# The attention front runs one row further ahead, with five slots for stacks and values

### Which function is being tuned?

```python
x_diff = concat([0, xt[:, 1:] - xt[:, :-1]])
x_emb = einsum('btc,dc->btd', x_diff, W_ve) + b_ve
h = einsum('btd,ed->bte', (ewma(x_emb) + flip(ewma(flip(x_emb)))) * 0.5, W_lin) + b_lin
# attention, on layernorm(h)
q, k, v = split(einsum('bsh,oh->bso', x, w_qkv))            # 8 heads of 16
attn = einsum('bhqd,bhkd->bhqk', q, k) / sqrt(16)
attn = softmax(attn + where(pos <= 0, pos * log(0.9), 0))
h = h + einsum('bsh,oh->bso', einsum('bhqk,bhkd->bqhd', attn, v), w_out) + b_out
# experts, on layernorm(h): gates by pooled tokens, top 2 of 8 for a row
h = h + einsum('ebso,be->bso', gelu(gelu(x @ w1 + b1) @ w2 + b2), g)
```

### What does the change do?

Every stage of the front moves one row ahead: the parts and values are now those of row i+4. The ring has five slots and the scratch four rows. The pipeline starts one iteration earlier. The fetch of a row's stacks moves from the end of the iteration in which its parts went out to the start of the next one in SyncE's order.

```diff
-RING = 4
+RING = 5
+SCRATCH = 4
...
     def slot(self):
-        return self.u % RING
+        return (self.first + self.u) % RING
...
-    for i in range(-3, B + 2):
+    for i in range(-4, B + 2):
...
-    return row.first * (16 * each // RING) + 16 * each * (row.u // RING + 1)
+    return 16 * each * ((row.first + row.u) // RING + 1)
...
-        scratch = [nc.dram_tensor(f"scratch{i}", (4, D, T), BF16, kind="Internal").ap() for i in range(2)]
+        scratch = [nc.dram_tensor(f"scratch{i}", (4, D, T), BF16, kind="Internal").ap() for i in range(SCRATCH)]
...
             # SyncE
             def iteration(i):
-                ahead, new, nxt, done = i.plus(4), i.plus(3), i.plus(1), i.plus(-2)
+                ahead, new, late, nxt, done = (i.plus(k) for k in (5, 4, 3, 1, -2))
                 begins = begins_group(ahead) and ahead.group > 0
+                if late.exists:
+                    stack(late)
                 if begins:
                     normed_out(ahead.group)
                 if new.exists:
                     parts_out(new)
                 if nxt.exists:
                     max_rows(nxt)
                 if begins:
                     normed_rows(ahead.group)
-                if new.exists:
-                    stack(new)
...
             # GpSimd
-                scan, ahead, here, done = i.plus(6), i.plus(5), i.plus(4), i.plus(-2)
+                scan, ahead, here, done = (i.plus(k) for k in (7, 6, 5, -2))
             # ScalarE
-                ahead, new, nxt, old, done = i.plus(5), i.plus(3), i.plus(1), i.plus(-1), i.plus(-2)
+                ahead, new, nxt, old, done = (i.plus(k) for k in (6, 4, 1, -1, -2))
             # VectorE
-                scan, ahead, new, mid, nxt, old, done = (i.plus(k) for k in (6, 5, 3, 2, 1, -1, -2))
+                scan, ahead, new, mid, nxt, old, done = (i.plus(k) for k in (7, 6, 4, 2, 1, -1, -2))
             # TensorE, with the waits in qk, values, turn_max, turn_to_tokens and turn_norm2 moved by one row too
-                ahead, new, mid, nxt, old, done = (i.plus(k) for k in (5, 3, 2, 1, -1, -2))
+                ahead, new, mid, nxt, old, done = (i.plus(k) for k in (6, 4, 2, 1, -1, -2))
```

More of the change, by code:

```diff
@@ L329, in parts_out @@
                 sp.wait_ge(s_qkl, row.count())
-                sp.dma_start(scratch[row.u % 2].rearrange("g p t -> p g t"), parts[:]).then_inc(s_parts[row.slot], 16)
+                sp.dma_start(scratch[row.u % SCRATCH].rearrange("g p t -> p g t"), parts[:]).then_inc(s_parts[row.slot], 16)
             def stack(row):
@@ L336, in stack @@
                     sp.dma_start(stacks[to * HD:(to + n) * HD, row.slot, which, :, :],
-                                 scratch[row.u % 2][first:first + n].rearrange("g (d h) t -> g d (h t)", d=HD)
+                                 scratch[row.u % SCRATCH][first:first + n].rearrange("g (d h) t -> g d (h t)", d=HD)
                                  ).then_inc(s_stack[row.slot], 16)
@@ L863, in qk @@
                     pe.wait_ge(s_xqr[row.group % 2], 80 * (row.group // 2 + 1))
-                if row.after(6):
-                    pe.wait_ge(s_x2l, row.plus(-6).count())
+                if row.after(7):
+                    pe.wait_ge(s_x2l, row.plus(-7).count())
                 elif row.after(1):
@@ L873, in values @@
             def values(row):
-                if row.after(5):
-                    pe.wait_ge(s_h2, row.plus(-5).count())
+                if row.after(6):
+                    pe.wait_ge(s_h2, row.plus(-6).count())
                 elif row.after(1):
@@ L905, in turn_max @@
                     pe.wait_ge(s_mr, row.plus(-1).count())
-                ahead, past = row.plus(4), row.plus(3)
+                ahead, past = row.plus(5), row.plus(4)
                 if begins_group(ahead):
@@ L945, in turn_to_tokens @@
             def turn_to_tokens(row):
-                if row.plus(4).exists:
-                    pe.wait_ge(s_vsb, row.plus(4).count())
+                if row.plus(5).exists:
+                    pe.wait_ge(s_vsb, row.plus(5).count())
                 else:
@@ L972, in turn_norm2 @@
             def turn_norm2(row):
-                if row.plus(5).exists:
-                    pe.wait_ge(s_qkl, row.plus(5).count())
+                if row.plus(6).exists:
+                    pe.wait_ge(s_qkl, row.plus(6).count())
                 pe.wait_ge(s_xn2, row.count(NT))
```

### What does the profiler show before the change?

How to read it: one execution, slowest core, us unless ns; L and a number is a source line. 1 busy time by engine, 2 the same in 40 slices (tenths; PEclk the granted TensorE clock), 3 DMA queues, 4 the chain that set the end, 5 groups by cost and what they waited for, 6 DMA issues and landing times. The chain is left out here.

```text
span 1113.6 us, 29533 instructions
## 1 busy us (share of the span) xinstructions
PE 1012.6 (91%) x10088; PEld 827.0 (74%) x10088; DVE 874.6 (79%) x1978; ACT 756.5 (68%) x1841; POOL 185.4 (17%) x322
## 2 busy tenths in 40 slices
PE   2389999999999999999999999959999999999997
PEld 1267777777777777777777777738888888888886
DVE  3568878878868878878878868538888888888886
ACT  2247777777767777777677767727777777777775
POOL 3024124124224124124124212000000000000000
PEclk8579999999989999999999989959999999999999
DMA  2333433433432433433433432100111111111111
GB/s 59 84 87 93 118 101 96 117 104 96 120 102 84 118 109 88 120 105 86 116 109 93 120 97 74 34 28 23 48 49 48 49 49 49 49 49 48 48 48 38
DMA packets 108028, 87.76 MB, mean 79 GB/s; under 512 B 57568, under 2 KB 100584, under 8 KB 107888
## 3 DMA queue, kind: packets, MB, share of 16 engines
q1 hardware_dynamic: 107888, 85.88, 28.3%
HBM read 46.42 MB, written 38.91 MB: 77 GB/s over the span
## 5 line engine op out<-in xcount | busy, mean ns | idle before, releaser
L735 DVE TENSOR_REDUCE mx<-ps_s 125x2 f32<-125x500 f32 x512 | 335.1, 672 | 124.1 <-PE ps_s L898 121.8
L575 ACT ACTIVATE pt<-ps_st 125x500 f32<-125x500 f32 x512 | 296.7, 596 | 128.2 <-PE ps_st L923 125.9
L898 PE MATMUL ps_s<-stacks 96*125 96x250 bf16 x1024 | 203.9, 282 | 49.1 <-DMA stacks<-scratch 39.3
L1126 ACT ACTIVATE hid<-ps_h,b_sel 128x250 f32<-128x250 f32 x512 | 198.1, 470 | 60.1 <-PE ps_h L1266 59.6
L921 PE MATMUL ps_st<-stacks 100*125 100x250 bf16 x1024 | 235.9, 283 | 0.6 <-ACT pt L575 0.3
L923 PE MATMUL ps_st<-diag,identb 125*125 125x125 bf16 x1024 | 200.6, 221 | 0.0
L1266 PE MATMUL ps_h<-xt_all,ws 128*128 128x250 bf16 x1536 | 186.8, 271 | 0.0
L1276 PE MATMUL ps_e<-hid_h,ws 128*128 128x250 bf16 x1024 | 185.1, 270 | 0.2 <-DVE hid_l L1199 0.2
L921 PEld LDWEIGHTS ps_st<-stacks 100*125 100x125 bf16 x1024 | 141.7, 138 | 29.1 <-issue 14.4
L1266 PEld LDWEIGHTS ps_h<-xt_all,ws 128*128 x1536 | 149.9, 98 | 16.0 <-issue 0.2
L1199 DVE TENSOR_TENSOR hid_l<-hid,hid_h 128x1000 bf16<-128x1000 f32 x128 | 153.7, 1201 | 4.4
(11 more groups left out here) (176 smaller groups left out, 1369.1 us busy)
## 6 DMA issues: line engine op xcount, KB each, us to landing
scratch<-parts SPq DMA_DIRECT2D x64, 250.0 KB, 3.3
stacks<-scratch SPq DMA_DIRECT2D x128, 125.0 KB, 2.7
stacks<-scratch SPq DMA_DIRECT2D x128, 62.5 KB, 2.7
h_rows<-h_all SPq DMA_DIRECT2D x64, 125.0 KB
h_ring<-h_rows SPq DMA_DIRECT2D x64, 125.0 KB
out_h<-out_sb SPq DMA_DIRECT2D x64, 125.0 KB
wf<-in_w SPq DMA_DIRECT2D x16, 256.0 KB, 3.1
xq_dram<-xq SPq DMA_DIRECT2D x16, 250.0 KB, 2.4
```

Source lines behind the costliest of these rows:

```text
L575: act.activation(pt[0:P, h, :, :].rearrange("p a t -> p (a t)"), ps_st[h % 2][0:P, 0:NT * T], ACT.Exp, scale=LAMBDA).then_inc(s_exp, 1)
L735: dve.tensor_reduce(mx[0:P, h * NT:(h + 1) * NT], ps_s[h % 2][0:P, 0:NT * T].rearrange("p (a t) -> p a t", a=NT), AX_X, ALU.max).then_inc( ...
L898: last = pe.matmul(ps_s[h % 2][0:P, t * T:(t + 1) * T], head(0, row, h, ROWS_MAX, t * P, P), head(1, row, h, ROWS_MAX, 0, T), start=True, ...
L1126: last = act.activation(hid[:, k, c, :], ps_h[2 * k + half][:, j * T:(j + 1) * T], ACT.Gelu, bias=b1_sel[:, c, k, b:b + 1])
```

### How fast was the old version?

| what | value |
|---|---|
| time, median of 3 | 1113.65 us (1111.14 to 1128.72) |
| profiled execution, its own time | 1115.71 us |
| profiled execution, span | 1113.6 us |
| TensorE busy (matmul) | 1012.6 us, 91% |
| VectorE busy | 874.6 us, 79% |
| ScalarE busy | 756.5 us, 68% |
| TensorE busy from 130 to 670 us (attention) | 507.42 of 540 us |
| VectorE, ScalarE busy in the same stretch | 441.21 and 390.01 us |
| the same iteration's row maxima issued to DMA | at 380.39 and at 390.92 us |

### What happened to the run time?

The changed kernel takes 1078.27 us (median of 4 runs, 1077.64 to 1078.69). The kernel before takes 1113.52 us (median of 4, 1111.14 to 1128.72). The profiled executions have spans of 1113.6 and 1076.7 us, 36.9 us apart.

The account below looks back on a forecast made before the run. TensorE was taken as the attention phase's limit (busy 507.4 of 540 us), held mostly by waits for stacks. From 1113.65 us, 21 won and 2 added at the start gave about 1095 us, range 1086 to 1107.

Parts of the forecast that it names:

- The cause it named: Attention phase: TensorE's first score product of a row waits for its stacks, 39.3 us over the whole span.
- The step that failed first: TensorE's stack waits: nearly all of 39.3 us could go, the first of 7.15 us stays, which leaves 32 us.
- the loss to other waits: Attention phase: a third of the 32 us lost to VectorE's maxima and other hand-overs, so 21 us won.
- The cost at the start: Ahead of the first product: 1.1 us for VectorE filling a fifth slot, 1 us for the extra iteration.
- The feared way to slower: All 32 us return as VectorE and ScalarE waits, extra iteration costs 10.5 us beside 1.1: 1125 us; over 2% slower 0.04.
- One thing: Stack fetches: issued for a row needed a whole row later, transfers 0.2 to 1.6 us late become some 9 us early.

### Why was the prediction wrong?

**The cause it named was right.** The prediction said that TensorE waits for each row's stacks, which arrive just too late, and that a row of lead takes the wait away. The changed kernel has no wait for stacks left between its first and last exponentials, where the kernel before had 31.0 us in 34 waits; the prediction had counted 32 us, 1.2 of them ahead of the first exponential. When the stacks of the changed kernel were fetched at the old moment again, with its slots, its scratch rows and its earlier projections kept, it took 1132.0 us instead of 1078.3 (the kernel before beside it: 1113.8 us; why it came out above that stays open in part). Five slots and four scratch rows alone gave the kernel before nothing (1112.7 us, ratio 0.9995, 0.9965 to 1.0025). So the main cause of the gain is that the stacks are fetched a row earlier.

**The step that failed first: the wait was counted as its length only.** The sum had no term for the clock. TensorE's pauses for the stacks were followed by stretches in which its granted clock was 1.2 instead of 2.4 GHz: three in the kernel before, 17 us in all, each beginning within 2 us of the end of a wait of 1.1 to 1.6 us. The changed kernel has none among its rows but the end of the one in which it starts. TensorE's busy time there fell from 619.0 to 608.0 us for the same matmuls, 11.1 us. Of that, 17 us at half speed account for 8.5. The stretch at half clock in which each kernel starts reaches 11.1 us into the rows before and 8.4 us in the changed kernel, which accounts for 1.4 more; 1.2 us stay open. So a term of some 11 us, put at nothing, was missing from the sum.

That the clock is a cost of its own, beside the wait, shows in all eight traces together. Among the rows TensorE's busy time lies between 608 and 636 us in the seven kernels with the same matmuls. Less half of the time at half clock (the end of the starting stretch included) it is 601 to 606 us in every one of them, and 602 in the eighth, which has the added matmuls told of below, once their 28 us (an estimate) are off. And the falls stand at the waits for late data: all 36 falls of the clock among the rows, in seven kernels, lie between 1.1 us before and 1.6 us after the end of a pause of 0.9 to 3.8 us in which TensorE waited for stacks or input rows; the changed kernel has no pause of 0.9 us there, and no fall. The direct test points the same way. With the stacks held back to the old moment, matmuls put into TensorE's pause, some 28 us of extra work by an estimate, cut the time at half clock from 55 to 10 us. The median fell from 1132.0 to 1124.3 us, though four runs each, which overlap, don't set that apart from noise.

The prediction could have seen the term: the mean clock of the ten microseconds from 320 us was 0.73, and in them lay a wait of 1.29 us for stacks.

**The second: the loss to other waits was mis-sized.** A third of the 32 us, 10.7, was to turn into waits for VectorE and others. TensorE's idle time among the rows fell by 26.6 us for 31.0 us of stack waits gone, so 4.4 us turned into others: the waits for VectorE's maxima rose from 7.3 to 8.2 us, those for the variances from 2.6 to 5.3. VectorE is busy 521 of 624 us there and keeps pace.

**The cost at the start was a little too high.** 2 us were counted for the fifth slot and the extra iteration. The first scores came 2.4 us later: 1.1 us was the fill of the slot, as counted, 0.6 us stood already ahead of the fills, and 0.7 us is left for the extra iteration, which so mostly hid under the wait for the first stacks, as argued. At the first exponential 1.0 us was left of it, since a wait of 1.16 us for the second row's stacks had gone.

**The sum, with the measured terms:** 26.6 us of idle time and 11.1 us of busy time gained among the rows, 1.0 us lost at the start, 0.3 us gained behind the rows: 37.0 us, against 36.9 between the two spans. The forecast had 21 minus 2, which is 19.

**The feared way to slower did not come.** Neither did the pauses turn out to be slack that other hand-overs need, nor did the extra iteration cost a full row.

**One thing was right for a reason that was too simple.** The prediction said a transfer late by 0.2 to 1.6 us would become 9 us early, and read an ordinary row for it, whose wait was 0.17 us. Most of the waiting stood elsewhere: in one row of each group of four, where the five fetches of the next group's inputs go out ahead of the stacks. These 13 waits make up 15.7 of the 22.5 us from 130 to 670 us. When the changed kernel fetched the stacks behind these five, with no wait for parts, 23.1 us of waits stayed and the time was 1113.0 us (before, beside it: 1113.8). When it fetched them directly ahead of the five, the wait for stacks fell to 1.0 us, but the projections waited 22.6 us for the inputs, and the time was 1103.5 us (before, beside it: 1106.9). The row of lead was needed less for the length of a transfer than to take the stacks out of the one moment in which SyncE has two sets of fetches to issue: in the changed kernel they still go out behind that burst (377.4 us, the inputs from 374.1 us), but for a row whose scores come an iteration later, at 388.8 us.

**The spread of the times** fits the clock too. Four runs of the changed kernel lie within 1.1 us, 19 of the kernel before between 1104.3 and 1127.1. Of the ten executions with the stacks fetched behind the five input fetches, nine show a mean granted clock that falls from 0.965 to 0.952 while the time rises from 1100.1 to 1116.7 us: 0.013 of 1100 us is 14 of these 17 us. The tenth, of 1121.4 us, shows 0.974 and doesn't fit. Its record may begin only behind the start's stretch at half clock, as that of the changed kernel does; no trace shows it.

### What carries over to other kernels?

A short wait of TensorE for a late transfer costs its length and then something in clock, in the seven kernels here with such waits 0.2 to 0.8 of the waits' sum (half of the time at half clock, over the waits for stacks and inputs); look at the granted clock behind each wait before pricing it. When a fetch is late, read the whole queue that issues it at the row where it is latest: behind the other fetches the wait stayed (23.1 us), a swap handed it to its neighbour (22.6 us), while a lead of one iteration took it out of the burst (none left). The Trainium skill, page "DMA: Bandwidth & Descriptors", section "Rules for kernel authors", has the rule in general: issue the transfer early, compute, and wait late; the runs here agree, with 1078.3 against 1132.0 us, and add that its place in the issuing queue counts as much.

### What did the hardware show that was not expected?

The granted clock fell to half at pauses of only 0.9 to 3.8 us, in an engine that was over 90% busy. In the kernels that wait for transfers it did so in 2 to 11 stretches of 3.4 to 10.2 us. It did not fall behind every such pause: of the 13 rows of the kernel before that waited behind the input fetches, each for 1.0 us or more, three were followed by half clock. Which pauses bring it is not settled by these runs. A pure addition of TensorE work, 252 matmuls, cost a kernel nothing: its median fell by 7.7 us, in four runs each that overlap.
